# Expert loop of a routed feed-forward layer: two or four units to a loop turn, two or four result buffers

### What is the reference?

```python
def _moe(tokens, router_w, w1, b1, w2, b2):
    logits = tokens.astype(jnp.float32) @ router_w.astype(jnp.float32).T
    probs = jax.nn.softmax(logits, axis=-1)
    rw, re = jax.lax.top_k(probs, TOP_K)                 # TOP_K = 2
    rw = rw / jnp.maximum(rw.sum(-1, keepdims=True), 1e-12)
    combine = jnp.zeros((N, E), tokens.dtype).at[jnp.arange(N)[:, None], re].set(rw)
    out = tokens
    for e in range(E):                                   # 8 experts
        h = jax.nn.gelu(tokens @ w1[e] + b1[e], approximate=False)
        y = h @ w2[e] + b2[e]
        out = out + combine[:, e:e + 1] * y
    return out
...
x = x + _L0_gnn_ref(_layernorm(x, axis=-1), edge_index, ...)
x = x + _L0_ffn_ref(_layernorm(x, axis=-1)[None], ...)[0]
```

### Which lines change?

A loop turn holds four units instead of two, written out. `ye` and `ids` have four buffers each; `xe`, `w1_of`, `xe_t`, `ge_t` and `ysum` keep two. Each unit of a turn has one semaphore for its two indirect DMAs, which counts to 32, instead of one for each half. VectorE's wait for the buffer stands ahead of L1119 as before, and ScalarE's wait stands once ahead of both halves. GpSimd's waits for earlier units go over four semaphores, with the same number of units as before. The number of turns is the number of units divided by four, rounded up, instead of by two; the tables' length stays 36.

```diff
+    UNITS = 4
+    MIN_ROUNDS = -(-TOPK * N // (PAIR * UNITS))
+    MAX_ROUNDS = -(-MAX_PAIRS // UNITS)
+    NTAB = UNITS * MAX_ROUNDS + 4
...
-        ye = [halves(expert([2 * D], F32)) for _ in range(2)]
+        ye = [halves(expert([2 * D], F32)) for _ in range(UNITS)]
-        ids = [expert([2], U32) for _ in range(2)]
+        ids = [expert([2], U32) for _ in range(UNITS)]
-        ye_out = [[sem(f"ye_out{s}{h}") for h in range(2)] for s in range(2)]
+        ye_out = [sem(f"ye_out{u}") for u in range(UNITS)]
...
@@ SyncE: loads
-                for s in range(2):
-                    i = n * 2 + s
+                for u in range(UNITS):
+                    i, s = n * UNITS + u, u % 2
...
@@ GpSimd: adds to out
-                for s in range(2):
-                    i = n * 2 + s
+                for u in range(UNITS):
+                    i = n * UNITS + u
                     before_it = pool.value_load(tab_wi[0:1, bass.ds(i, 1)], min_val=0, max_val=MAX_PAIRS)
-                    for q in range(2):
-                        for h in range(2):
-                            pool.wait_ge(ye_out[q][h], (before_it + (1 - q)) // 2 * 16 + 16)
+                    for q in range(UNITS):
+                        pool.wait_ge(ye_out[q], (before_it + (UNITS - 1 - q)) // UNITS * 32 + 32)
                     for h in range(2):
-                        pool.wait_ge(S["ye_in"], n * 4 + (2 * s + h + 5))
+                        pool.wait_ge(S["ye_in"], n * (2 * UNITS) + (2 * u + h + 5))
                         pool.sem_inc(S["pool_held"], 1)
-                        g.indirect_dma_start(out, ...ids[s][:, h:h + 1]..., ye[s][:, h, :],
+                        g.indirect_dma_start(out, ...ids[u][:, h:h + 1]..., ye[u][:, h, :],
                                              None, bounds_check=N - 1, oob_is_err=False, compute_op=ALU.add
-                                             ).then_inc(ye_out[s][h], 16)
+                                             ).then_inc(ye_out[u], 16)
@@ VectorE: bias and row numbers
-            def result(i, n, s):
+            def result(i, n, u):
+                s = u % 2
-                for h in range(2):
-                    dve.wait_ge(ye_out[s][h], n * 16 + 16)
-                v.tensor_copy(ids[s], tab_id[:, bass.ds(i * 2, 2)])
+                dve.wait_ge(ye_out[u], n * 32 + 32)
+                dve.sem_inc(S["held"], 1)
+                v.tensor_copy(ids[u], tab_id[:, bass.ds(i * 2, 2)])
...
@@ TensorE
-                for s in range(2):
-                    i = n * 2 + s
+                for u in range(UNITS):
+                    i, s = n * UNITS + u, u % 2
                     result(i, s)
-                    hidden(i + 2, s, n * 16 + 32)
-                    turn_rows(1 - s, n * 16 + (32 + 16 * s))
+                    hidden(i + 2, s, n * 32 + 16 * (u // 2 + 2))
+                    turn_rows(1 - s, n * 32 + 16 * ((u + 3) // 2 + 1))
@@ ScalarE: weigh
-            def weigh(i, n, s):
+            def weigh(i, n, u):
+                s = u % 2
                 act.wait_ge(S["ysum_in"], i + 3)
+                act.wait_ge(ye_out[u], n * 32 + 32)
                 for h in range(2):
-                    act.wait_ge(ye_out[s][h], n * 16 + 16)
-                    a.activation(ye[s][:, h, :], ysum[s][:, h, :], ACT.Copy, scale=tab_c[:, bass.ds(i * 2 + h, 1)]
+                    a.activation(ye[u][:, h, :], ysum[s][:, h, :], ACT.Copy, scale=tab_c[:, bass.ds(i * 2 + h, 1)]
                                  ).then_inc(S["ye_in"], 1)
```

More of the change, by code:

```diff
@@ L64, in build @@
     MAX_PAIRS = (TOPK * N) // PAIR + NE
-    MIN_ROUNDS = (-(-TOPK * N // PAIR) + 1) // 2
-    MAX_ROUNDS = (MAX_PAIRS + 1) // 2
-    NTAB = 2 * MAX_ROUNDS + 4
+    UNITS = 4
+    MIN_ROUNDS = -(-TOPK * N // (PAIR * UNITS))
+    MAX_ROUNDS = -(-MAX_PAIRS // UNITS)
+    NTAB = UNITS * MAX_ROUNDS + 4
     MID_BATCH = 3
@@ L480, in _ @@
             sp.wait_ge(S["padded"], 16 * NE)
-            for s in range(2):
-                for h in range(2):
-                    sp.wait_ge(ye_out[s][h], 16)
+            for u in range(UNITS):
+                sp.wait_ge(ye_out[u], 32)
             for q in range(2):
@@ L493, in _ @@
             with sp.Fori(0, rounds) as n:
-                for s in range(2):
-                    i = n * 2 + s
+                for u in range(UNITS):
+                    i, s = n * UNITS + u, u % 2
                     row = row_of(i + 3)
-                    sp.wait_ge(S["xe_tr"], n * 2 + (s + 2))
+                    sp.wait_ge(S["xe_tr"], n * UNITS + (u + 2))
                     sp.sem_inc(S["held"], 1)
-                    sp.wait_ge(S["meta_in"], n * 2 + (s + 2))
+                    sp.wait_ge(S["meta_in"], n * UNITS + (u + 2))
                     sp.sem_inc(S["held"], 1)
                     load_rows(row, 1 - s)
-                    sp.wait_ge(S["hid"], n * 2 + (s + 1))
+                    sp.wait_ge(S["hid"], n * UNITS + (u + 1))
                     sp.sem_inc(S["held"], 1)
                     load_w1(i + 2, s)
-            for s in range(2):
-                for h in range(2):
-                    sp.wait_ge(ye_out[s][h], rounds * 16 + 16)
-                    sp.sem_inc(S["held"], 1)
+            for u in range(UNITS):
+                sp.wait_ge(ye_out[u], rounds * 32 + 32)
+                sp.sem_inc(S["held"], 1)
         @block.gpsimd
@@ L582, in _ @@
             pool.wait_ge(S["zeros"], 1)
[L583 to L586, removed]
+            for u in range(UNITS):
+                for h in range(2):
+                    at = NE * REGION + (2 * u + h) * (PAIR // 8)
+                    pool.dma_start(xs_dram[at:at + PAIR // 8, :], pad_t[0:PAIR // 8, :]).then_inc(ye_out[u], 16)
             pool.sem_inc(S["tok_free"], KEPT)
@@ L600, in _ @@
             with pool.Fori(0, rounds) as n:
-                for s in range(2):
-                    i = n * 2 + s
+                for u in range(UNITS):
+                    i = n * UNITS + u
                     before_it = pool.value_load(tab_wi[0:1, bass.ds(i, 1)], min_val=0, max_val=MAX_PAIRS)
-                    for q in range(2):
-                        for h in range(2):
-                            pool.wait_ge(ye_out[q][h], (before_it + (1 - q)) // 2 * 16 + 16)
+                    for q in range(UNITS):
+                        pool.wait_ge(ye_out[q], (before_it + (UNITS - 1 - q)) // UNITS * 32 + 32)
                     for h in range(2):
-                        pool.wait_ge(S["ye_in"], n * 4 + (2 * s + h + 5))
+                        pool.wait_ge(S["ye_in"], n * (2 * UNITS) + (2 * u + h + 5))
                         pool.sem_inc(S["pool_held"], 1)
-                        g.indirect_dma_start(out, bass.IndirectOffsetOnAxis(ap=ids[s][:, h:h + 1], axis=0), ye[s][:, h, :],
+                        g.indirect_dma_start(out, bass.IndirectOffsetOnAxis(ap=ids[u][:, h:h + 1], axis=0), ye[u][:, h, :],
                                              None, bounds_check=N - 1, oob_is_err=False, compute_op=ALU.add
-                                             ).then_inc(ye_out[s][h], 16)
+                                             ).then_inc(ye_out[u], 16)
         def group_onehots(dve, group, slot):
@@ L1081, in _ @@
             v.tensor_scalar(skip, cum[0], -1.0, REGION / PAIR, ALU.mult, ALU.add)
-            link(v.tensor_scalar(nround_i[:, 1:2], total, 1.0, None, ALU.add))
+            link(v.tensor_scalar(nround_i[:, 1:2], total, float(UNITS - 1), None, ALU.add))
             def over(a, n):
@@ L1098, in _ @@
             v.tensor_copy(tab_wi, tab_w)
-            v.tensor_scalar(nround_i[:, 0:1], nround_i[:, 1:2], 1, None, ALU.logical_shift_right).then_inc(S["table"], 1)
+            v.tensor_scalar(nround_i[:, 0:1], nround_i[:, 1:2], UNITS.bit_length() - 1, None, ALU.logical_shift_right).then_inc(S["table"], 1)
             dve.wait_ge(S["ew_in"], 16 * 2 * NE)
@@ L1112, in keep_meta @@
                 last.then_inc(S["meta_in"], 1)
-            def result(i, n, s):
+            def result(i, n, u):
+                s = u % 2
                 e = dve.value_load(tab_ei[0:1, bass.ds(i, 1)], min_val=0, max_val=NE - 1)
-                dve.wait_ge(S["meta_in"], n * 2 + (s + 1))
-                for h in range(2):
-                    dve.wait_ge(ye_out[s][h], n * 16 + 16)
-                v.tensor_copy(ids[s], tab_id[:, bass.ds(i * 2, 2)])
-                dve.wait_ge(S["ye_in"], n * 4 + (2 * s + 2))
-                dve.wait_ge(S["ye_ps"], n * 2 + (s + 1))
+                dve.wait_ge(S["meta_in"], n * UNITS + (u + 1))
+                dve.wait_ge(ye_out[u], n * 32 + 32)
+                dve.sem_inc(S["held"], 1)
+                v.tensor_copy(ids[u], tab_id[:, bass.ds(i * 2, 2)])
+                dve.wait_ge(S["ye_in"], n * (2 * UNITS) + (2 * u + 2))
+                dve.wait_ge(S["ye_ps"], n * UNITS + (u + 1))
                 v.tensor_tensor(ysum[s], y_ps[s], ew(eb2_sb, e, 0).rearrange("p (h n) -> p h n", h=1)
@@ L1128, in _ @@
```

(12 more changed lines are left out.)

### What did one profiled run look like?

One profiled execution on the slowest core, in us unless ns is written; L12 is line 12 of the kernel. 1 busy time (PEld: TensorE's weight loads), 2 busy tenths in 40 slices (PEclk: granted clock), 3 DMA queues, 4 the chain that ended last, 5 costly groups with the idle time before them and its releaser, 6 DMA issues.

```text
span 637.4 us, 11408 instructions
## 1 busy us (share of the span) xinstructions
PE 560.5 (88%) x3021; PEld 332.4 (52%) x3022; DVE 350.4 (55%) x1199; ACT 222.8 (35%) x422; POOL 181.1 (28%) x175
## 2 busy tenths in 40 slices
PE   5999999999999999998999999999603998797993
PEld 3445545555555555553545454454302777676772
DVE  5977666667666676643556657667770222212221
ACT  5667734444435444421010000000010544445452
POOL 4830000000000000000304253343460474765774
PEclk9999999999999999999999999999855999898998
DMA  8321200111111111127313365432274686787883
GB/s 271 119 66 59 84 28 31 50 50 50 36 40 51 50 44 32 51 51 229 94 58 101 118 191 153 156 126 85 74 213 108 149 176 145 138 167 143 179 171 57
DMA packets 70581, 66.84 MB, mean 105 GB/s; under 512 B 11989, under 2 KB 68676, under 8 KB 70542
## 3 DMA queue, kind: packets, MB, share of 16 engines
q1 hardware_dynamic: 55486, 50.61, 26.6%
q0 software_dynamic: 11456, 14.25, 12.1%
q10 hardware_dynamic: 3600, 1.48, 0.9%
HBM read 38.11 MB, written 29.14 MB: 106 GB/s over the span
## 4 chain that ended last, share of the span: by engine, by line
PE 46%; DMA 16%; issue 13%; DVE 12%; POOL 7%; POOLq 2%; ACT 1%; SPq 0%; DVEq 0%; ACTq 0%
PE bank L1243 21%; DMA out<-adj 11%; PE counts_ps L638 6%; PE bank L1233 6%; PE bank L1158 5%; PE counts_ps L1243 4%; POOL xs_dram L574 3%; POOL stat L567 2%; POOL out L611 2%; DMA y<-y_dram 1%; DMA xs_dram<-w,onehots 1%; PE counts_ps L1385 1%; DVE adj L1122 1%; DMA xs_dram<-onehots 1%; DMA y<-in_x 1%
## 5 line engine op out<-in xcount | busy, mean ns | idle before, releaser
L1243 PE MATMUL bank<-y,adj 128*128 128x512 f16 x625 | 154.7, 379 | 0.4 <-ACT zt L1451 0.4
L1243 PE MATMUL counts_ps<-y,adj 128*128 128x512 f16 x625 | 144.3, 379 | 2.1 <-DMA y<-y_dram 2.1
L611 POOL DMA_INDIRECT out<-adj x56 | 87.0, 1553 | 67.1 <-ACT adj L1580 36.1
L645 ACT ACTIVATE adj<-counts_ps 128x1000 f32 (+1 forms) x80 | 80.2, 1004 | 61.2 <-PE counts_ps L638 61.2
L1243 PEld LDWEIGHTS counts_ps<-y,adj 128*128 128x128 f16 x625 | 60.7, 101 | 64.9 <-DMA y<-y_dram 4.1
L1243 PEld LDWEIGHTS bank<-y,adj 128*128 128x128 f16 x625 | 57.8, 97 | 59.5 <-issue 13.7
L1385 PE MATMUL counts_ps<-adj 128*128 128x256 f32 x240 | 62.3, 405 | 14.8 <-ACT adj L1566 13.3
L555 POOL IOTA onehots<- 128x8 int32 x1 | 0.1, 143 | 231.5 <-PE counts_ps L638 231.5
L1385 PEld LDWEIGHTS counts_ps<-adj 128*128 128x128 f32 x240 | 46.1, 200 | 28.4 <-ACT adj L1566 18.9
L638 PEld LDWEIGHTS counts_ps<-onehots 125*128 125x128 f16 x640 | 41.1, 98 | 27.1 <-issue 10.8
L624 DVE TENSOR_TENSOR onehots<-iota,lo_t 125x1024 f16<-125x1024 f16 x80 | 54.5, 682 | 0.3 <-DVE rdeg L894 0.2
(11 more groups left out here) (230 smaller groups left out, 630.6 us busy)
## 6 DMA issues: line engine op xcount, KB each, us to landing
adj<-in_L_ffn_w SPq DMA_DIRECT2D x38, 256.0 KB, 3.4
adj<-xs_dram SPq DMA_DIRECT2D x31, 264.0 KB, 2.9
rows<-z_dram SPq DMA_DIRECT2D x49, 128.0 KB, 2.1
z_dram<-zt SPq DMA_DIRECT2D x36, 128.0 KB, 1.7
rows<-in_x SPq DMA_DIRECT2D x24, 128.0 KB
out<-yo SPq DMA_DIRECT2D x24, 128.0 KB
y_dram<-yo SPq DMA_DIRECT2D x23, 128.0 KB, 1.7
y<-y_dram SPq DMA_DIRECT2D x4, 640.0 KB, 6.6
```

The costliest lines, as they stand in the source:

```text
L611: g.indirect_dma_start(out, bass.IndirectOffsetOnAxis(ap=ids[s][:, h:h + 1], axis=0), ye[s][:, h, :], None, bounds_check=N - 1, oob_is_err ...
L645: nc.scalar.activation(adj[:, :, bass.ds(at, GW * WD)].rearrange("p b (h d) -> p b h d", d=WD), counts_ps[:, 2 * (group % 2):2 * (group % ...
L1243: last = te.matmul(to, adj[:, b, t * P:(t + 1) * P], y[:, b, :], start=(b == 0), stop=(b == NT - 1))
```

### What were the times without the change?

| what | value |
|---|---|
| median of 3 | 641.64 us |
| the profiled execution's own time | 639.34 us |
| its span in the profile | 637.4 us |
| mean granted TensorE clock | 0.964 |
| busy share of the span: PE, DVE, ACT, POOL | 88%, 55%, 35%, 28% |
| DMA, mean over the span | 105 GB/s |

### Faster or slower?

The kernel now needs 2.6% less time.

The changed kernel took 625.38 us (624.16 to 626.14, 4 runs) where the one before took 641.59 (641.18 to 642.04): 16.2 us less, a ratio of 0.974 (0.9725 to 0.9757). The forecast was 632.5, in a range of 628 to 637.5: right direction, too small a gain. The profiled execution of the changed kernel took 625.75 us, its span is 624.0.

A forecast was written before the change was run, and what follows sets the result against it. A landing ring was taken to bound the expert loop; opened, TensorE's and GpSimd's paces remain, GpSimd's with ordering waits. An end 8 to 13 us earlier, less some 2 for fuller DMA engines, gave 9 off: 632.5 us, range 628 to 637.5.

The forecast's parts named there:

- a ring: Expert loop: a result buffer frees only when its unit lands, two units later; about 4.5 us a unit, opened by the change.
- TensorE's 13.3 us of waiting for ScalarE: Before the hidden layer, TensorE stands still 13.3 us because ScalarE's in-order program copies the turned rows late.
- TensorE at 4.1 us: Expert loop after the change: 20 matmuls a unit at 49 per 10 us, so 115 us for 28 units, 14 less.
- GpSimd at 3.7 us a unit plus its ordering waits: Expert loop: two additions a unit, each 1.55 plus 0.30 us, 104 us in all; 114 to 121 with three to five waits.
- ordering waits: GpSimd's waits for earlier units of other experts, idle 3.81 and 3.60 us before additions with ready data; no buffer removes them.
- their end moves from 631 to 620: End of GpSimd's additions in the expert loop: near 620 instead of 631 us, landing behind it unchanged, 8 to 13 us off.
- Minus 2 us because the DMA engines are nearly full: DMA engines already 77 to 92% busy, so a denser loop lengthens landings and loads; some 2 us taken off the gain.
- 9 forecast: Whole kernel: the gain in us forecast after some 2 us were taken off for longer landings and loads.

### Why the prediction had the cause right and the gain too small

The main cause of the 16.2 us: with two result buffers, the loop ran in a ring. A buffer came free when its unit's additions to `out` had landed; only then did VectorE copy the row numbers and add the bias, ScalarE weigh, and GpSimd issue the next additions. One lap, about 9 us, carried two units. Four buffers open the ring: VectorE's wait for landings fell from 88.6 us to 31.3, and from the first addition to the end of the last the loop took 118.7 us instead of 132.1 and 135.6 in two traces of before. With the four-unit loop and the one count kept and only the two buffers put back, the kernel took 642.73 us, ratio 1.0007 to the kernel before; with all four but only three units allowed under way, 628.77. So the buffers make the gain; the fewer loop turns and the one count bring nothing by themselves.

Point by point:

- *VectorE's 88.6 us of waiting for landed additions is a ring that bounds the loop, and TensorE's 13.3 us of waiting for ScalarE comes from it.* Right. They fell to 31.3 and 1.2 us, and with only the two buffers put back they were 90.6 and 20.4. The Trainium skill (Perfetto Trace Analysis, "Optimization Strategy") says that the same gap repeating on the engine that should be saturated can mean that there is no room for the next tile, with too few buffers for instance. This trace agrees as to the buffers, with 26 such waits before and 14 after, though here the gaps stood on VectorE, which was busy a quarter of the loop, and had to be followed through ScalarE to TensorE.
- *Next in line come TensorE at 4.1 us and GpSimd at 3.7 us a unit plus its ordering waits, 114 to 121 us for GpSimd's program.* Right for GpSimd: 118.7 us measured, of which 103.7 are 56 additions at their fixed pace, 11.8 three long stalls in which it waits for earlier units of other experts to land, and 3.2 all other waits. With a fifth of TensorE's matmuls left out, the additions took 118.4. TensorE's 4.1 us was somewhat too much: between 520 and 530 us of the changed kernel it did 53 matmuls in 9.94 busy us, 3.75 us for a unit's 20. The prediction had TensorE as the slower of the two but for the ordering waits; at 3.75 and 3.7 us a unit they are level.
- *No buffer takes the ordering waits away.* Right. The same three additions stall after the change, for 3.91, 3.91 and 4.85 us instead of 3.46, 3.81 and 3.60. Of GpSimd's idle time beyond the fixed 0.30 us for each addition, 28.5 us (32.0 in the second trace of before) became 15.0, and the three stalls are 11.8 of what is left.
- *The additions begin near 502 us, and their end moves from 631 to 620.* Both old numbers were misread: the first addition starts at 500.4, and 630.9 is the start of the last, which ends at 632.4. So a unit took 4.7 us and not 4.5. The old end is 1.4 us off; the new one, 619.1 and not 620, another 0.9.
- *Minus 2 us because the DMA engines are nearly full.* This step failed. They did get fuller (up to 101% of a 10 us stretch) and the median landing longer: from 4.3 to 4.5 us for an addition, from 2.9 to 3.5 for the rows. But a landing costs time only where something on the path waits for it. TensorE waited for no row load and 3.0 us in all for weights, and the additions' landings kept GpSimd waiting only in the three stalls and for at most 3.2 us beside them. The stalls sum to 12.7 us, 1.8 more than in the first trace of before, yet 0.4 more than in its second (12.3): most of that, too, is the quick trace and not the denser loop.
- *The gain of the trace is the gain of the kernel.* This failed too, and no other term cost more. The profiled execution of before took 639.34 us, 2.3 less than the timed median, and the quickness lay in the very loop under study: 132.1 us of additions, against 135.6 in a second profile of the same kernel. The forecast took its gain from the quick trace and its start from the slower median, and so lost 2.3 us. That the first profile was a quick one was chance; that it lay below every timed run was to be seen.

Together: 9 forecast, plus 2.0 taken off for nothing, 1.4 misread and 0.9 of the end, is the 13.4 us by which the two traces differ, rounding aside. To reach the 16.2 measured, 2.3 come from the quick trace of before, 0.4 from the changed kernel's trace, which lies that much above its own median, and 0.2 from outside the spans. The range (to 628) missed by 2.6 us. With a gain of 13.4 in place of 9 the forecast would have been 628.2, just inside it: the difference between trace and median, for which the prediction had no term, is what put the result outside.

What stays open: whether the loop could be shorter without the ordering stalls; a kernel without them was not tried. Which of the two buffers, results or row numbers, matters more was not separated, and four buffers in a loop of two units a turn were not run, so that what the longer turn adds once the ring is open is not known.

### What carries over to other kernels?

An engine that waits again and again for its *consumer's* transfer to land can be in a ring that bounds the loop, even if it is idle for three quarters of the time, as VectorE was here: add up one lap, divide by the number of buffers, and compare that with the next slowest engine's own pace, which is as far as more buffers can bring the program. Here that was 9 to 10 us over two buffers, 4.7 us a unit, against GpSimd's 3.7 us a unit and its stalls; a third buffer brought most of it and a fourth some 3 us. Put the profiled execution's own time beside the timed median before subtracting: where the stage under study waits for transfers, the trace can be a few microseconds off for that stage alone. And don't charge for longer landings unless a row names who waits for them. A wait that stays after the change need not be such a ring: VectorE's last 31.3 us were GpSimd, the slowest engine, keeping all four buffers full.

### What did the runs show of the hardware?

The same program's expert loop took 132.1 us in one execution and 135.6 in another, with nothing changed. The median landing of an addition was 4.3 us in both; 1.45 us of the difference lie in the three ordering stalls. That a ring through DMA landings hands each late landing on would explain the rest, but no run shows it. Issuing an indirect addition cost GpSimd 1.55 us whether two units were under way or four, with the DMA engines at 80 or at 100% of a stretch. With a fifth of TensorE's matmuls left out, its mean granted clock was 0.82 of 2.4 GHz between 540 and 550 us, where it was busy 6.2 of 10 us, so for part of that stretch it had the lower of the two levels, 1.2 GHz; the changed kernel had 1.00 there, busy 9.3 of 10. The mean result matmul took 391 ns instead of 380. Over the last 59 us the means were 0.91 and 0.98, in part because TensorE's last matmul ended at 607.8 us instead of 612.5.
